# A recurrent kernel's input products: wide and narrow matmuls alternated by quarters of the depth, one bias wait placed ahead of them

## The diff under test

The low wide products of x stay first. Then TensorE waits for the narrow bank's bias (and, where a chunk of z begins, for z), and after that one loop over the four quarters of the depth does, for each quarter: the 4 high wide products of x, the 8 narrow products of x (lo, hi), the 8 narrow ones of z (lo, hi). Before, the 16 high wide products came ahead of that wait, then 32 narrow ones of x, then 32 of z. The matmuls are the same ones.

```diff
--- before.py
+++ after.py
@@ -693,25 +693,26 @@
                     if sn == 0:
                         pe.wait_ge(x_split_lo, 2 * (cn + 1))
                     pe.wait_ge(a_bias, 1 if first else n + 2)
-                    for a in (1, 0):
-                        for k in range(KT):
-                            for j in range(KT):
-                                mm(rows(p_a, j, 0, NA), x_stat(pn, k, sn), gates(wx, a, k, j, 0, NA), start=False,
-                                   stop=False, skip_group_check=True)
+                    for k in range(KT):
+                        for j in range(KT):
+                            mm(rows(p_a, j, 0, NA), x_stat(pn, k, sn), gates(wx, 1, k, j, 0, NA), start=False, stop=False,
+                               skip_group_check=True)
                 if l0 or l3:
                     pe.wait_ge(b_bias, 1 if first else n + 2)
-                if l0:
-                    for a in (1, 0):
-                        for k in range(KT):
+                q, t = l3_at(pn, sn)
+                if l3 and t == 0:
+                    pe.wait_ge(z3_lo, KT * (cn - 2))
+                for k in range(KT):
+                    if l0:
+                        for j in range(KT):
+                            mm(rows(p_a, j, 0, NA), x_stat(pn, k, sn), gates(wx, 0, k, j, 0, NA), start=False, stop=False,
+                               skip_group_check=True)
+                        for a in (1, 0):
                             for j in range(KT):
                                 mm(rows(p_b, j, 0, P), x_stat(pn, k, sn), gates(wx, a, k, j, NA, P), start=False,
                                    stop=False, skip_group_check=True)
-                if l3:
-                    q, t = l3_at(pn, sn)
-                    if t == 0:
-                        pe.wait_ge(z3_lo, KT * (cn - 2))
-                    for a in (1, 0):
-                        for k in range(KT):
+                    if l3:
+                        for a in (1, 0):
                             for j in range(KT):
                                 mm(rows(p_b, j, P, P), z_stat(q, k, t), wzs(a, k, j), start=False, stop=False,
                                    skip_group_check=True)
```

## The computation

```python
def step(carry, xw_t):                       # layer 0, xw_t = x_t @ Wx + b
    prev_h, prev_c = carry
    a = xw_t + prev_h @ Wh                   # 4 gates of 512: i, f, o, g
    ...
    next_c = f * prev_c + i * g
    next_h = o * jnp.tanh(next_c)
...
def step(h, z_t):                            # layer 3, z = output of layer 2
    gate = jax.nn.sigmoid(h @ Wh.T + z_t @ Wz.T + b)
    h_new = jnp.tanh(h * leak + gate * z_t)
```

## Baseline

| | |
|---|---|
| time, median of 3 runs | 3210.14 us (3207.56 to 3212.03) |
| profiled execution: time, span | 3196.66 us, 3194.9 us |
| TensorE (PE) busy | 2886.4 us, 90% |
| weight loads (PEld) busy | 2181.3 us, 68% |
| VectorE (DVE) busy | 2549.7 us, 80% |
| ScalarE (ACT) busy | 1720.8 us, 54% |
| GpSimd (POOL) busy | 1326.6 us, 42% |
| share of the chain that ended last | PE 68%, DVE 19%, ACT 4%, issue 4% |
| mean granted TensorE clock | 0.977 of full |

### One profiled run, no edit

One profiled execution on the slowest core, in us unless ns is written; L12 is line 12 of the kernel. 1 busy time (PEld: TensorE's weight loads), 2 busy tenths in 40 slices (PEclk: granted clock), 3 DMA queues, 4 the chain that ended last, 5 costly groups with the idle time before them and its releaser, 6 DMA issues.

```text
span 3194.9 us, 222490 instructions
## 1 busy us (share of the span) xinstructions
PE 2886.4 (90%) x102314; PEld 2181.3 (68%) x102314; DVE 2549.7 (80%) x7696; ACT 1720.8 (54%) x4801; POOL 1326.6 (42%) x1578
## 2 busy tenths in 40 slices
PE   4778999999999999999999999999999999999765
PEld 3556677777777777777777777777777777777543
DVE  5768888878888888888888888888888788888854
ACT  4556655555555555555555555555555555555532
POOL 1654444444444343444334344444444444444520
PEclk9989999999999999999999999999999999999875
DMA  5420000000000000000000000000000000000000
GB/s 189 159 82 24 17 11 24 25 24 25 19 24 12 24 25 24 25 24 18 24 12 25 24 25 24 25 18 20 16 25 24 24 24 18 25 11 25 16 16 15
DMA packets 18970, 96.70 MB, mean 30 GB/s; under 512 B 2016, under 2 KB 2016, under 8 KB 14960
## 3 DMA queue, kind: packets, MB, share of 16 engines
q1 hardware_dynamic: 18032, 82.46, 7.2%
HBM read 65.68 MB, written 16.78 MB: 26 GB/s over the span
## 4 chain that ended last, share of the span: by engine, by line
PE 68%; DVE 19%; ACT 4%; issue 4%; DMA 2%; POOL 2%; DVEq 0%; SPq 0%; POOLq 0%; ACTq 0%
PE p_fig L699 18%; PE p_fig L730 9%; PE p_fig L735 8%; PE p_og L750 7%; PE p_og L707 6%; PE p_m L764 6%; PE p_og L716 5%; PE p_og L741 5%; PE p_proj L641 4%; DVE gates_turned L1058 2%; DMA stage<-pieces_dram 2%; DVE o_gate_turned L1064 1%; DVE p_conv L948 1%; DVE p_c_pre_g L1081 1%; ACT p_fig L512 1%
## 5 line engine op out<-in xcount | busy, mean ns | idle before, releaser
L387 POOL TENSOR_TENSOR conv<-conv,conv_products 128x256 f32<-128x256 f32 x960 | 678.3, 732 | 1409.1 <-DVE p_c_pre_g L1081 1409.1
L512 ACT ACTIVATE p_fig<-small_params 128x384 f32<-128x384 f32 x512 | 252.8, 494 | 811.7 <-DVE gates_turned L1058 803.9
L1058 DVE STREAM_TRANSPOSE gates_turned<-p_fig 128x384 f32<-128x384 f32 x512 | 297.0, 580 | 280.2 <-PE p_fig L735 274.2
L699 PE MATMUL p_fig<-wx_lo,x_split 128*32 128x384 bf16 x8192 | 432.9, 330 | 91.8 <-ACT p_fig L512 89.2
L730 PE MATMUL p_fig<-wh_lo,states_split 128*32 128x384 bf16 x8192 | 432.1, 327 | 3.3 <-issue 2.2
L735 PE MATMUL p_fig<-wh_hi,states_split 128*32 128x384 bf16 x8192 | 429.5, 326 | 3.5 <-issue 3.5
L699 PE MATMUL p_fig<-wx_hi,x_split 128*32 128x384 bf16 x8192 | 427.4, 328 | 0.7 <-issue 0.7
L530 ACT ACTIVATE conv_products<-stage,small_params 128x256 f32<-128x256 f32 x960 | 427.0, 498 | 1.7
L948 DVE SCALAR_TENSOR_TENSOR p_conv<-stage,small_params,p_conv 128x256 f32<-128x256 f32 x896 | 412.3, 480 | 0.0
L699 PEld LDWEIGHTS p_fig<-wx_lo,x_split 128*32 128x32 bf16 x8192 | 173.2, 96 | 259.1 <-ACT p_fig L512 118.9
L1064 DVE STREAM_TRANSPOSE o_gate_turned<-p_og 128x256 f32<-128x256 f32 (+1 forms) x569 | 239.5, 421 | 92.0 <-PE p_og L750 90.4
(11 more groups left out here) (167 smaller groups left out, 6556.2 us busy)
## 6 DMA issues: line engine op xcount, KB each, us to landing
stage<-pieces_dram SPq DMA_DIRECT2D x20, 1024.0 KB, 5.2
x_in<-xT_dram SPq DMA_DIRECT2D x34, 512.0 KB, 4.4
x_res<-xT_dram SPq DMA_DIRECT2D x32, 512.0 KB, 3.5
out_dram<-stage SPq DMA_DIRECT2D x32, 512.0 KB, 3.1
stage<-pieces_dram SPq DMA_DIRECT2D x4, 2048.0 KB, 9.8
stage<-pieces_dram SPq DMA_DIRECT2D x1, 768.0 KB, 15.6
small_params<-small_dram SPq DMA_DIRECT2D x1, 620.0 KB, 3.6
x_res<-pieces_dram SPq DMA_DIRECT2D x1, 256.0 KB, 16.4
```

The costliest lines, as they stand in the source:

```text
L387: nc.gpsimd.tensor_tensor(t, t, prod[:, (n % RING) * C:(n % RING + 1) * C], ALU.add).then_inc(conv_add, 1)
L512: nc.scalar.activation(bank[:, lo % NA:lo % NA + hi - lo], sp[:, at + lo:at + hi], ACT.Copy).then_inc(done, 1)
L699: mm(rows(p_a, j, 0, NA), x_stat(pn, k, sn), gates(wx, a, k, j, 0, NA), start=False, stop=False, skip_group_check=True)
L1058: nc.vector.transpose(tza[:, :], p_a[:, 0:NA]).then_inc(a_turn, 1)
```

## Forecast, written ahead of the run

The prediction took TensorE to set the pace, handing over to VectorE and ScalarE on a slot's path. Stalls of 60 plus 15 us, about half let through, gave 3210 plus 38, 3248 us, range 3215 to 3278 us.

## Timing with the edit

New time over old: 1.0068, so slower.

The kernel with the change takes 3230.59 us (median of 4 runs, 3227.66 to 3236.91) against 3209.39 us before (median of 4 runs): a ratio of 1.0068, with a 95% interval of 1.0049 to 1.0087. That is 21 us slower.

What follows compares the result with a forecast made beforehand.

Steps and rivals of the forecast that it cites:

- Mixing: Alternating wide and narrow matmuls on TensorE in the block after the change: claimed to cost nothing, priced at zero.
- raw stall: TensorE's added wait for the narrow bias before the high wide products of x: 75 us before any is swallowed.
- slots with few side matmuls: Slots where TensorE's wait for the wide bias is short: about 15 us of added stall, an estimate.
- What was swallowed: Where VectorE, full of side work, begins the next transpose late: about half of the 75 us vanishes, 38 us passes.
- TensorE has no slack: TensorE takes new states at 1642.46, ready at 1642.41, so a delay was claimed to pass on at once.
- The strongest way to the other side: TensorE's gaps without releaser vanish by alternating, bias waits hide behind VectorE: about 3190 us; faster by over 0.2%: chance 0.07.

## Review

### Why the prediction was right

**Main cause.** A slot is one step of the recurrence, 16 slots are a chunk and 32 chunks the run; slots are numbered within their chunk. The high products of x for the wide bank (16 matmuls with 384 columns) now come after TensorE's wait for the narrow bank's bias, which they do not use. In the slots where TensorE already waits for the wide bias, ScalarE has the narrow one ready only 0.46 us after these products could start. With that wait moved alone, and all matmuls left in their old order, the kernel took 3227.24 us against 3208.05; the whole change took 3230.59 against 3209.39. With the change whole and the bias copied earlier it took 3208.24.

**Mixing costs next to nothing, but not nothing.** The prediction put zero on alternating wide and narrow matmuls. From the first high wide product to the next state product the trace has a median of 1.543 us in either order where nothing waits. With the alternation kept in the nine slots of sixteen where the bias is early, the kernel took 3210.38 us, 0.1% above 3208.05. The mean shows what the median hides: in these nine slots the stretch takes 14.07 to 14.11 us a chunk in three kernels that keep the old order and 14.18 to 14.29 us in three that alternate, because more of the blocks are long. That is 2 to 7 us in a run, the size of the 5.9 us by which the change with the early copy (3208.24 us) stands above the kernel before with the same copy (3202.32 us). Each figure is from one profile, but both ways point the same way: the prediction's zero is short by perhaps 0.1 to 0.2%.

The Trainium skill, TensorE: Matmul & The Clock Gate, section on packing small matmuls, says that matmuls start and end strictly in program order. In the block after the change this case's trace agrees on the starts: the groups start in the program's order, 0.16 to 0.17 us after a wide group of four and 0.05 to 0.06 us after a narrow one, and in steady state no high wide product starts before the wait ahead of it ends. It does not hold everywhere. In the kernel before, in 28 of its first 496 slots, a state product starts after some that follow it in the program, as here, where the last low products come behind the first high ones (timeline: start us, duration us, engine, line, operation, count):

```profile
1649.56 0.43 PE L741 MATMUL p_og<-wh_lo,states_split 128*32 128x128 bf16 x14
...
1649.78 0.23 PE L741 MATMUL p_og<-wh_hi,states_split 128*32 128x128 bf16 x3
1649.83 0.22 PE L741 MATMUL p_og<-wh_lo,states_split 128*32 128x128 bf16 x1
```

**Size of the raw stall.** It was forecast as 130 times 0.46 us, 60 us, in slots where TensorE already waits for the wide bias, and 15 us in slots with few side matmuls. Measured on the stretch from the low to the high wide products: about 0.51 us in each of slots 6, 7, 8 and 14, and about 0.15 us in slots 9, 10 and 11, together 2.49 us a chunk by medians; 32 chunks make 80 us. By means it is 2.60 us and 83 us. Forecast: 75. The slots are those of the forecast: 4 slots of 16 with 0.51 us make 65 us where 60 were forecast. The 15 us for the others was forecast from no row of its own; that slots 9 to 11 came to 14 us is in part luck.

**What was swallowed.** Half was forecast to vanish where VectorE is late. 21 of about 80 us reached the end, so the share that gets through is the term that was mis-sized: 38 us were let through, nearly twice too many. The prediction read from slot 6 that TensorE has no slack and that a delay passes on at once. The traces show that this slot's delay is taken back in the next one. The first fence shows the last wide state products of that next slot before the change, the second the same products after it, with VectorE's work (timeline: start us, duration us, engine, line, operation, count):

```profile
1643.13 0.82 PE L735 MATMUL p_fig<-wh_hi,states_split 128*32 128x384 bf16 x16
```

```profile
1654.02 1.16 DVE L976 TENSOR_TENSOR_SCAN state<-decay_tile,v_bt 64x256 f32<-64x256 f32 x1
...
1654.28 0.82 PE L736 MATMUL p_fig<-wh_hi,states_split 128*32 128x384 bf16 x16
...
1655.10 0.45 DVE L949 SCALAR_TENSOR_TENSOR p_conv<-stage,small_params,p_conv 128x256 f32<-128x256 f32 x1
...
1655.47 0.57 DVE L1059 STREAM_TRANSPOSE gates_turned<-p_fig 128x384 f32<-128x384 f32 x1
```

VectorE goes from its scan to a convolution tap to the transpose of the wide bank without a break. Before, the last wide state products ended at 1643.95 and the transpose began at 1644.80, 0.85 us later; after the change they end at 1655.10 and it begins 0.37 us later. From the new states to the transpose it is 2.39 us both times (1642.41 to 1644.80, 1653.08 to 1655.47). So VectorE, not TensorE, sets when the wide bank is read in that slot, and a stall of 0.5 us ahead of it changes nothing. The median of the stretch from the state products to the low wide products fell from 3.48 to 2.99 us in slot 7 and from 4.26 to 3.76 us in slot 8, 0.99 us a chunk or 32 us. What shortened is TensorE's later wait for the wide bias (89.2 us in the run before, 77.5 after) and, in slot 8, its wait for the side result `y_lo` of VectorE (10.1 us before, 1.0 after). Of three stalls in slots 6 to 8 about one arrives: the three slots together grew from 17.32 to 17.80 us.

The other part is less clear. TensorE's gaps without a visible releaser, summed over all its lines, are 70.9 us before and 50.8 us after. They are 59.8 us with the wait moved alone, and 73.6 to 75.2 us in the three kernels without the stall (the change with the early copy, the change only where the bias is early, and the kernel before with the early copy). So the gaps shrink with the stall and not with the alternation. That an idle TensorE lets its instruction supply catch up would explain it, and is not shown. Slot 7's part of these gaps is hidden by VectorE as well, so the two effects overlap and cannot be added. By means, all that TensorE's stretches ahead of the low wide products gave back is 1.48 us a chunk, 47 of the 83 us; with 2 us from the stretches behind, 34 us remain in the pair of profiles and 21 us in the medians, the difference being mostly the profile of before, which is a quick execution.

**Where it was passed on.** Slots 9, 10, 11 and 14 have no such slack. They grew by 0.13, 0.09, 0.12 and 0.38 us.

**The strongest way to the other side** was that fewer gaps in the supply and VectorE's lateness hide everything and the time ends near 3190 us. VectorE's lateness is there and gave back some 30 us, less than the stall. The fewer gaps by alternating are not there: with the stall taken away, the gaps are no smaller than before and the alternated blocks are a little longer.

### What to carry to other kernels

Where two groups of matmuls with different preconditions are mixed, the later precondition moves ahead of all of them: price the mix by how long after the first group could start the second's condition is met, slot by slot, not by the average. Before reordering an engine at 90%, check whether the other engine can give its signal earlier: here one copy on ScalarE, moved ahead of a sigmoid, brought the change from 3230.59 us back to 3208.24. A median over blocks can hide a cost that sits in a few long ones: compare means too. And of a stall on the busiest engine, only what falls in slots that it sets itself arrives at the end.

### What was not expected of the hardware

- Changing the width of the moving operand after every 4 wide and 16 narrow matmuls (384 and 128 columns, on four groups of 32 output partitions) left the median at 1.543 us for 16 wide and 64 narrow products. The mean rose by 0.01 to 0.02 us a block, as 36 to 41 blocks of 234 were longer than 1.6 us instead of 21 to 24.
- Matmuls on different groups of output partitions did not always start in program order: in 28 of 496 slots of the kernel before some state product starts behind later ones.
- From the end of ScalarE's copy to the start of the matmul that waits for it the traces show 0.05 to 0.06 us.
- A ScalarE copy of 0.37 us placed ahead of a sigmoid did not delay it in the slots with both layers: it used time in which ScalarE waited for the sums anyway, and the next instruction started 0.31 us after it, before its recorded end. Where layer 3 runs alone it delayed the sigmoid by 0.06 us.
